# Moving VectorE sums of the hidden blocks: T sums from step 2 on with spread adapter splits, and the first pair's second and third sum by halves

## What was changed

In `down`, the last pair's hidden sums move from step 0 to step 4, and the seven T1 sums from steps 0-6 to steps 2-8. The splits of the next group's gathered adapter blocks (`AT_STEPS`, read by ScalarE's `at_high` and VectorE's `at_low`) move from steps 13, 21, 29, 37 to 14, 27, 37, 42. In the first pair of each group, `u2 = s1 + BB` and `u3 = u2 + BC` are each made as two halves, gate half (index 0) first; TensorE's product 5 waits for the gate half before its first six matmuls and for the up half before its other six.

```diff
--- before.py
+++ after.py
@@ -73,10 +73,10 @@
 NGU = 2 * PAIRS
 
 XT_STEPS = (8, 9, 10, 11, 26, 30, 31, 33)
-AT_STEPS = (13, 21, 29, 37)
+AT_STEPS = (14, 27, 37, 42)
 BG_STEPS = (0, 1)
 
-T4_STEP = 12
+SUMS_STEP, T1_STEP, T4_STEP = 4, 2, 12
 R21_STEPS, R12_STEPS = (22, 24), (23, 25)
 R22_STEPS, C22_STEPS = (32, 34), (35, 36)
 C11_STEPS, C21_STEPS = (38, 39), (43, 44)
@@ -345,6 +345,7 @@
         s1_made = sem("first_product_copied")
         u2_made = sem("second_sum_made")
         u3_made = sem("third_sum_made")
+        gate_step = sem("first_pair_gate_sum_made")
         c22_made = sem("hidden22_made")
         c21_made = sem("hidden21_made")
         c12_made = sem("hidden12_made")
@@ -1475,6 +1476,17 @@
                 dve.wait_ge(dw_hi, p + 1)
                 low(dw_comb[:, :, 1], dw_comb[:, :, 1].bitcast(F32), dw_comb[:, :, 0]).then_inc(dw_split, 1)
 
+            def first_sums(g):
+
+                n = PAIRS * g
+                dve.tensor_tensor(u2[:, 0], s1[:, 0], BB[:, 0], ALU.add).then_inc(gate_step, 1)
+                dve.wait_ge(prod_done, 14 * n + 8)
+                dve.wait_ge(gate_step, 2 * g + 1)
+                dve.tensor_tensor(u3[:, 0], u2[:, 0], BC[:, 0], ALU.add).then_inc(gate_step, 1)
+                dve.tensor_tensor(u2[:, 1], s1[:, 1], BB[:, 1], ALU.add).then_inc(u2_made, 1)
+                dve.wait_ge(u2_made, n + 1)
+                dve.tensor_tensor(u3[:, 1], u2[:, 1], BC[:, 1], ALU.add).then_inc(u3_made, 1)
+
             def pair(g, p):
                 n = PAIRS * g + p
                 q = TILES * g + PRODS * p
@@ -1489,14 +1501,17 @@
                 if p == 0:
                     dve.wait_ge(z_split, 14 * (g + 1))
                 wait(dve, mul_done, 4 * n)
-                dve.tensor_tensor(u2[:], s1[:], BB[:], ALU.add).then_inc(u2_made, 1)
                 if p:
+                    dve.tensor_tensor(u2[:], s1[:], BB[:], ALU.add).then_inc(u2_made, 1)
                     w_low(q + 5)
+                else:
+                    first_sums(g)
                 if last:
                     act_low(g, 0)
-                dve.wait_ge(prod_done, 14 * n + 8)
-                dve.wait_ge(u2_made, n + 1)
-                dve.tensor_tensor(u3[:], u2[:], BC[:], ALU.add).then_inc(u3_made, 1)
+                if p:
+                    dve.wait_ge(prod_done, 14 * n + 8)
+                    dve.wait_ge(u2_made, n + 1)
+                    dve.tensor_tensor(u3[:], u2[:], BC[:], ALU.add).then_inc(u3_made, 1)
                 dve.wait_ge(u3_made, n + 1)
                 dve.tensor_tensor(u3[:], u3[:], BD[:], ALU.add).then_inc(c22_made, 1)
                 w_low(q + 6)
@@ -1528,13 +1543,13 @@
                 for i in range(STEPS):
                     if i + 3 < STEPS:
                         act_low(g, i + 3)
-                    if i == 0:
+                    if i == SUMS_STEP:
                         hidden_sums(g, PAIRS - 1)
-                    if i < PAIRS:
-                        n = PAIRS * g + i
-                        dve.wait_ge(act_split, STEPS * g + i + 1)
-                        dve.wait_ge(t2_made, n + 1)
-                        dve.tensor_tensor(hidden(g, 0, 0, i), hidden(g, 1, 1, i), t2s[:, i], ALU.subtract
+                    if T1_STEP <= i < T1_STEP + PAIRS:
+                        p = i - T1_STEP
+                        dve.wait_ge(act_split, STEPS * g + p + 1)
+                        dve.wait_ge(t2_made, PAIRS * g + p + 1)
+                        dve.tensor_tensor(hidden(g, 0, 0, p), hidden(g, 1, 1, p), t2s[:, p], ALU.subtract
                                           ).then_inc(t1_made, 1)
                     if T4_STEP <= i < T4_STEP + PAIRS:
                         p = i - T4_STEP
@@ -1811,10 +1826,15 @@
                     elif j == 4:
                         pe.wait_ge(s1_made, n + 1)
                     elif j == 5:
-                        pe.wait_ge(u3_made, n + 1)
+                        if p:
+                            pe.wait_ge(u3_made, n + 1)
+                        else:
+                            pe.wait_ge(gate_step, 2 * g + 2)
                     else:
                         pe.wait_ge(c22_made, n + 1)
                     for m in range(2):
+                        if j == 5 and m and not p:
+                            pe.wait_ge(u3_made, n + 1)
                         split3(PROD_BANK[j][:, m],
                                [[w_r[:, j, part, 2 * P * m + P * k:2 * P * m + P * (k + 1)] for part in range(2)]
                                 for k in range(2)],
```

## What the kernel has to compute

```python
def _anemll_linear(x, w, su, sv):
    w_eff = w * (su @ sv)
    return jnp.einsum('bsh,oh->bso', x, w_eff)
a = _anemll_linear(x, gate_w, gate_su, gate_sv)      # 512 -> 1792
b = _anemll_linear(x, up_w, up_su, up_sv)            # 512 -> 1792
d = jax.nn.silu(a) * b
return _anemll_linear(d, down_w, down_su, down_sv)   # 1792 -> 512
# cond1(x): x @ base_weight.T + bias + per-sample LoRA (adapter chosen by index)
```

## Baseline

| | before |
|---|---|
| time, median of 3 | 1239.7 us (1239.67 to 1240.81) |
| profiled execution, own time | 1238.03 us |
| its span, granted clock | 1236.2 us, 0.994 |
| PE busy | 1182.7 us (96%) |
| PE weight load busy | 991.4 us (80%) |
| VectorE busy | 925.0 us (75%) |
| ScalarE busy | 524.6 us (42%) |
| GpSimd busy | 191.9 us (16%) |
| chain that ended last | PE 79%, DVE 13%, DMA 3%, ACT 3%, issue 2% |

### Its profile

The page is one execution under the profiler, slowest core; times in us unless marked ns, Lnnn a source line. Parts: engine busy times, 40 slices in busy tenths (PEclk is TensorE's granted clock), DMA queues, the critical chain, the costliest instruction groups (busy, mean ns, idle before and its releaser), DMA issues.

```text
span 1236.2 us, 15589 instructions
## 1 busy us (share of the span) xinstructions
PE 1182.7 (96%) x5700; PEld 991.4 (80%) x5700; DVE 925.0 (75%) x1499; ACT 524.6 (42%) x954; POOL 191.9 (16%) x205
## 2 busy tenths in 40 slices
PE   2899999999899999999999999999999999999998
PEld 2878888778788878887888788878887888888886
DVE  7875776664898899838777995687779938777876
ACT  7522222233545446444334552633435525343443
POOL 0131437100000017200000370000006400000000
PEclk9999999999999999999999999999999999999999
DMA  8659878763366679512333794133349631333663
GB/s 290 208 165 306 267 243 275 238 224 123 112 235 221 227 261 337 194 62 77 103 94 106 242 310 160 35 103 94 91 133 317 229 109 59 95 88 99 207 235 130
DMA packets 120112, 219.41 MB, mean 177 GB/s; under 512 B 11234, under 2 KB 61538, under 8 KB 114276
## 3 DMA queue, kind: packets, MB, share of 16 engines
q1 hardware_dynamic: 114660, 210.02, 51.5%
q0 software_dynamic: 5376, 8.40, 2.1%
HBM read 172.08 MB, written 46.30 MB: 177 GB/s over the span
## 4 chain that ended last, share of the span: by engine, by line
PE 79%; DVE 13%; DMA 3%; ACT 3%; issue 2%; SPq 1%; DVEq 0%; ACTq 0%
PE bank_d L1598 19%; PE bank_c L1598 18%; PE bank_a L1598 17%; PE bank_b L1598 10%; PE ps_base L1598 7%; PE ps_conv L1598 3%; DVE z_r L1032 2%; PE ps_ag L1643 1%; ACT z_r L735 1%; DMA xa<-in_x_t 1%; PE ps_scale L1605 1%; DVE w_r L1032 1%; DMA down_scratch<-dstage 1%; DVE act_r L1032 1%; DMA w_r<-gate_up_scratch 1%
## 5 line engine op out<-in xcount | busy, mean ns | idle before, releaser
L1598 PE MATMUL bank_c<-z_r,w_r 128*128 128x512 f32 x672 | 162.2, 390 | 4.5 <-DVE u L1499 4.5
L1598 PE MATMUL bank_d<-z_r,w_r 128*128 128x512 f32 x672 | 161.5, 389 | 3.1 <-DVE u L1519 3.1
L1598 PE MATMUL bank_a<-z_r,w_r 128*128 128x512 f32 x672 | 161.5, 389 | 0.0
L1598 PEld LDWEIGHTS bank_c<-z_r,w_r 128*128 128x128 f32 x672 | 125.6, 188 | 33.1 <-issue 7.3
L1598 PEld LDWEIGHTS bank_d<-z_r,w_r 128*128 128x128 f32 x672 | 126.1, 188 | 29.6 <-issue 3.5
L693 POOL DMA_INDIRECT low_raw<-in_lora_a,ia_u x96 | 96.8, 1008 | 331.0 <-DVE bg_r L1032 302.6
L1598 PEld LDWEIGHTS bank_a<-z_r,w_r 128*128 128x128 f32 x672 | 125.9, 188 | 25.9
L1032 DVE TENSOR_TENSOR w_r<-w_r 128x512 fp32r<-128x512 f32 x196 | 131.0, 685 | 1.2 <-ACT w_r L735 1.1
L735 ACT ACTIVATE act_r<-act 128x512 fp32r<-128x512 f32 x140 | 88.2, 631 | 83.1 <-PE bank_c L1598 24.8
L735 ACT ACTIVATE w_r<-w_r 128x512 fp32r<-128x512 f32 x196 | 110.9, 620 | 5.7 <-DMA w_r<-gate_up_scratch 5.6
L1032 DVE TENSOR_TENSOR act_r<-act,act_r 128x512 fp32r<-128x512 f32 x140 | 97.4, 698 | 20.4 <-ACT act_r L735 20.0
(11 more groups left out here) (248 smaller groups left out, 1966.9 us busy)
## 6 DMA issues: line engine op xcount, KB each, us to landing
w_r<-gate_up_scratch SPq DMA_DIRECT2D x84, 512.0 KB, 3.8
wdn<-down_split_scratch SPq DMA_DIRECT2D x28, 1024.0 KB, 5.5
wdn<-down_split_scratch SPq DMA_DIRECT2D x28, 768.0 KB, 4.6
toep<-kernel_scratch SPq DMA_DIRECT2D x32, 512.0 KB, 4.3
xa<-in_x_t SPq DMA_DIRECT2D x8, 1024.0 KB, 9.6
x_scratch<-x1t SPq DMA_DIRECT2D x8, 1024.0 KB, 7.2
res<-x_scratch SPq DMA_DIRECT2D x8, 1024.0 KB, 5.6
out_x<-res SPq DMA_DIRECT2D x8, 1024.0 KB, 5.0
```

The source lines that it names most:

```text
L1598: last = pe.matmul(out, wk[a], xk[b], start=start and n == 0, stop=stop and n == total - 1, skip_group_check=more)
```

## Timing with the edit

Change in run time: -0.39%.

The changed kernel took 1234.3 us (median of 6 runs, 1232.97 to 1236.57), the kernel before on the same occasions 1239.68 us (1235.74 to 1240.81). The ratio is 0.9961, with a 95% interval of 0.9949 to 0.9973: 0.4% faster, 5.4 us by the medians. The range of 1230.3 to 1236.5 us held it.

The account below looks back on a forecast made before the run. The prediction took TensorE to bound the groups, standing still for VectorE where the change acts. Its terms, 5.5 us for down plus 2.1 for the first pairs less 1.0 of new stall, gave 6.6 us: 1233.1 us, range 1230.3 to 1236.5.

Parts of the forecast that it names:

- What ended last where the change acts: In the groups: TensorE bounds them, and stands still for VectorE at the two places where the change acts.
- The first pair: Product 5's 0.83 us wait for the whole u3 goes: 0.8 us in three groups, less 0.1 each, 2.1 us.
- The start of down, groups two to four: Waits for split operands go, with 0.4 us lost inside; 0.35 us of new stall at steps 8 and 12.
- The start of down, first group: Down's operand wait of 1.6 us and 0.4 inside it go, 0.35 comes back: 1.65 us won.
- The first group's pairs: Halves gain 0 there: the following 3.1 us wait is for VectorE itself, so the time returns there.
- The rival that was given: Down's step 4 backlog isn't absorbed: 10.5 us lost against 7.6 gained, 1242.6 us; slower by over 0.2%: 0.04.
- The sum: Whole kernel: 5.5 us of down waits plus 2.1 for first pairs, less 1.0 of new stall, 6.6 us.

## Afterwards

### Why the prediction was right, and where it was not

**The main cause.** The kernel is 5.4 us faster (7.5 us when both kernels were timed again, 1232.26 against 1239.79 us) because TensorE no longer waits for VectorE at two places from the second group on: at the start of down, where the split of step 4's operand stood behind two hidden sums and a T1 sum in VectorE's queue, and in the first pair, where a product waited for a sum of 1.22 us when only half of it was needed. The two traces' stages from the second group on give 3.47 us for down (1.45 + 1.43 + 0.59) and 1.95 for the pairs (3 x 0.65). With the halves alone the pairs were 133.8 us instead of 134.4, down was unchanged, and the kernel took 0.9980 of its time (0.9969 to 0.9992). With the T sums and adapter splits alone down was 67.1 us instead of 68.5, the pairs were unchanged, and it took 0.9951 (0.9935 to 0.9968). By the medians the two parts alone are worth 2.0 and 5.5 us, 7.5 us together. That the stages from the second group on give 5.4 us, the same as the first timing, is chance: in those two traces the first group took 1.6 us more, and the code ahead of it 2.4 us more, than in the kernel before.

**What ended last where the change acts.** It was forecast that TensorE bounds the groups, and stands still only at these two places. Right in groups two to four, where the stages shortened by the waits that were removed, less the small stalls named below.

**The first pair.** Forecast: 0.83 us less in each of three groups, 0.1 given back, 2.1 us in all. Measured: 1.95 us. VectorE does the halves in 0.69 us each, 1.38 instead of 1.22 us for a whole sum; 0.83 - 0.65, about 0.2 us, was given back rather than 0.1, at the next product.

The Trainium skill, "VectorE: DVE Perf Modes", section "The TRN2 errata", says that an operation that reads from SBUF pays a fixed extra time for each instruction, however long its operand; the traces agree, for sums with one operand in SBUF and one in PSUM, in that two halves took 0.16 us more than one whole.

**The start of down, groups two to four.** Forecast: waits of 1.1, 1.1 and 0.5 us go away, with 0.4 us more inside the first two of them, against 0.35 us of new stall in those two groups. Measured: the waits went, and the split of step 4's operand starts 3.93 us after the first down matmul instead of 5.86, the 1.9 us earlier that were forecast; the new stall was 0.42 us (42 matmuls in 10.10 us instead of 9.68). Half of it comes from the two hidden sums put into step 4, half from the `xt` splits, as was forecast: with the `xt` splits put two steps later the seven steps took 9.72 us from start to start in the second group, not 9.93, and undisturbed ones take 9.52. Net 1.45 us against 1.15 (1.1 + 0.4 - 0.35) forecast in the second group, since 0.7 us and not 0.4 had been lost beside the old wait (steps 0 to 6 took 9.52 us from start to start instead of 11.32, and 1.10 of this was the wait), and 0.59 against 0.5 us in the last.

**The start of down, first group: the step that was mis-sized.** Forecast: the 1.6 us wait and 0.4 us inside it vanish, 0.35 comes back, 1.65 us won. Measured: 0.05 us in the first pair of traces (69.18 to 69.13 us). Steps 0 to 6 did take 1.9 us less from start to start (10.10 instead of 11.98 us), but steps 7 to 13 took 1.9 us more (11.43 instead of 9.52). Stalls stood at step 8 (0.39 us) and step 12 (0.89 us); one at step 3 (0.28 us) is not new, as a second trace of the kernel before has 0.47 us there. The stall at step 12 wasn't in the forecast for what caused it: the old wait had hidden a load. `xt` lands 12.1 us after its issue, in a stretch where the DMA engines are 94 to 99% busy, and it is read at step 8. With TensorE 2 us further on, ScalarE waited 1.7 us for that load instead of 0.2, and as it works in order, the operand of step 12 waited with it. Over the traces with the sums moved back the two go together: with waits of 1.0, 1.2, 1.2, 1.4, 1.5 and 1.7 us for the load TensorE stalled 0.19, 0.35, 0.38, 0.55, 0.63 and 0.89 us at step 12. With the `xt` splits put two steps later both vanished, while the stall at step 8 stayed; since about 0.2 us of the second group's stall went with these splits too, where no load was waited for, it is the graded row more than this run that shows the load's part, up to 0.7 us. Part of the gain is left: the first down stage took 69.18, 69.66 and 69.78 us in the three traces with the sums at their old steps, and 68.23 to 69.13 us, 68.8 on average, in the six with the sums moved back and the `xt` splits at their old steps. That is 0.8 us won, half of the 1.65 forecast.

**The first group's pairs.** Forecast: nothing, since the following wait of 3.1 us is VectorE's own and takes back what the halves give. Right in kind: the wait became 4.1 us. The first trace of the changed kernel seemed to say more, 1.62 us lost, as the granted clock fell to 0.50 behind that wait. This was no effect of the change: a second trace of the kernel before has the same fall behind the same 3.16 us wait, twelve matmuls in 4.58 us instead of 2.98. With the clock fallen in both, the first group's pairs took 140.65 us before and 140.28 after; over all traces with that fall the four with halves there took 140.3 to 141.4 us and the four without 140.3 to 141.1, 140.7 us on average in each. When the down weights' splits were taken out of VectorE's way there, it turned into two waits, one and four products later, and longer in all (2.4 and 4.5 us), because the splits of the next pair's down weights wait for the stores of the first ones: in this stretch VectorE and the stores set the pace, not the sums.

**The rival that was given.** A backlog at step 4 of down that stops TensorE 3.5 us in each of three groups would have made 1242.6 us. It exists, but at 0.4 us a group; the rest was absorbed, by the three operand buffers as was forecast, though no run varied their number.

**The adapter splits.** Spreading them over later steps of down had no term in the forecast. With the sums moved back and these splits at their old steps down took 67.2 us instead of 67.1 in the trace, about 0.1 us a group. That kernel's time, 1237.66 us with runs from 1231.8 to 1244.9, was less of a gain than this explains (0.9970 to 1.0014 against 0.9935 to 0.9968), and the difference stays open.

**The sum.** Forecast 6.6 us, of which 4.5 for down and 2.1 for the pairs; the medians give 5.4 us, and 7.5 us when timed again. The stages give 3.5 for down in the last three groups, 0.8 on average for down in the first, and about 2.0 for the pairs, 6.2 us in all. That this is so near to the forecast is luck in part: down in the second and third group was forecast 0.3 us too low in each, which makes up for two thirds of the 0.85 us too high in the first. Two traces alone don't show the first group's part (its pairs and down together took 208.95 and 210.43 us before, 210.52 and 208.51 after).

### What to carry to other kernels

A wait that is the bottleneck's own may be hiding a slower one: before counting a wait as gain, look at what lands during it, above all loads read by an engine that works in order, and at how long after their issue they land. Work that nothing needs soon is best put behind the split or sum that the bottleneck engine waits for, spread so that each step's extra work fits into what the operand buffers allow; here the two hidden sums put into one step, with the splits that join four steps later, still cost 0.4 us. And a part worth half a per cent is to be judged stage by stage in the traces, with the kernel before traced twice, as one trace of it may hold an event, or lack one, that is as large as the part.

### What the runs showed of the hardware

Behind TensorE's wait in the first group's second pair the granted clock fell to its lower level, 0.50 (1.2 GHz), in nine of ten traces, with waits of 3.15, 3.16, 3.38, 3.42, 4.02, 4.06 (twice), 4.12 and, elsewhere, 4.47 us. In one trace, of the kernel before, it stayed up behind 3.15 us, and it stayed up behind a wait of 2.42 us. The length of the wait alone doesn't decide it: in the code ahead of the change, at the waits for `x1t`, it fell behind 1.79, 1.84 and 1.94 us in three traces and stayed up behind 2.19 and 2.74 us in two others. The twelve matmuls behind a fall took 4.4 to 4.6 us, in one case 5.4, against 3.0 at the full clock, so a fall cost 1.4 to 2.4 us; part of it comes back, as VectorE catches up meanwhile and later waits are gone (in the pairs of the first group, waits for `u3` of 1.3 us in the first trace of before and 0.7 in the second).

The Trainium skill, "TensorE: Matmul & The Clock Gate", section "What's actually happening", says that the throttled state is the default and "activity releases the throttle"; the traces agree, with a granted clock of 0.50 when the 4.06 us wait of the changed kernel's first trace ended at 342.26 us, and 1.00 again from 348 us on, after matmuls without a pause.

Two halves of a VectorE sum took 1.38 us where the whole took 1.22. The two loads of `xt` issued in the first group's down, while the DMA engines were 86 to 99% busy, took 11.1 and 12.1 us to land; by the profile's medians over the span other transfers of 1,024 KB took 5.0 to 9.8 us.
